# A one-core Flamingo block: key loads in halves, row maxima head by head, mask branch inside the first pass

**Profiler page.** The page is one execution under the profiler, slowest core; times in us unless marked ns, Lnnn a source line. Parts: engine busy times, 40 slices in busy tenths (PEclk is TensorE's granted clock), DMA queues, the critical chain, the costliest instruction groups (busy, mean ns, idle before and its releaser), DMA issues.

```text
span 445.4 us, 10135 instructions
## 1 busy us (share of the span) xinstructions
PE 413.1 (93%) x3747; PEld 239.2 (54%) x3747; DVE 322.2 (72%) x693; ACT 274.3 (62%) x575; POOL 120.8 (27%) x266
## 2 busy tenths in 40 slices
PE   7987999999999999999999999999987999999855
PEld 2525454545554555555555455555544676777644
DVE  3891678677677899888889888888986744527634
ACT  2502556676676777777777677777765666654123
POOL 4814663436332115000011500001150000001732
PEclk9998999999999999999999999999999999999979
DMA  8866924539567741504224040432532364561111
GB/s 284 166 162 127 223 105 100 184 77 323 157 171 240 177 83 38 98 8 93 69 43 97 26 99 11 90 70 40 97 98 64 93 183 138 140 176 55 52 32 36
DMA packets 31806, 50.37 MB, mean 113 GB/s; under 512 B 3612, under 2 KB 20188, under 8 KB 31756
## 3 DMA queue, kind: packets, MB, share of 16 engines
q1 hardware_dynamic: 29684, 47.53, 42.0%
q0 software_dynamic: 768, 1.57, 1.1%
q10 hardware_dynamic: 1304, 0.59, 0.5%
HBM read 36.00 MB, written 13.44 MB: 111 GB/s over the span
## 4 chain that ended last, share of the span: by engine, by line
PE 76%; DVE 10%; issue 3%; DMA 3%; ACT 2%; SPq 2%; another core or an unknown queue 2%; POOL 1%; DVEq 0%; POOLq 0%
PE banks L1491 21%; PE banks L1466 19%; PE banks L1448 15%; DVE chunk_max L1065 4%; PE banks L1538 4%; PE banks L1560 3%; PE banks L1340 3%; DVE chunk_max L1047 3%; PE banks L1334 3%; PE banks L1548 2%; PE banks L1568 1%; DMA ctx_in<-ctxT 1%; ACT probs L910 1%; DVE late L1249 1%
## 5 line engine op out<-in xcount | busy, mean ns | idle before, releaser
L1065 DVE TENSOR_REDUCE chunk_max<-banks 128x1 f32<-128x512 f32 (+1 forms) x390 | 239.7, 665 | 64.1 <-PE banks L1448 62.4
L910 ACT ACTIVATE probs<-banks 128x512 f32<-128x512 f32 x384 | 211.1, 603 | 77.6 <-PE banks L1466 76.5
L1466 PE MATMUL banks<-queries,keys 75*128 75x256 bf16 (+1 forms) x832 | 158.0, 273 | 2.1 <-ACT new_rows L894 0.7
L1448 PE MATMUL banks<-keys,queries 72*128 72x512 bf16 x480 | 144.6, 334 | 2.5 <-DVE chunk_max L1065 1.2
L1466 PEld LDWEIGHTS banks<-queries,keys 75*128 75x128 bf16 (+1 forms) x832 | 71.9, 100 | 73.7 <-issue 15.5
L1491 PE MATMUL banks<-probs,value_t 128*9 128x256 f32 x1536 | 97.5, 380 | 0.2 <-issue 0.2
L1491 PEld LDWEIGHTS banks<-probs,value_t 128*9 128x9 f32 x1536 | 34.7, 90 | 44.7 <-ACT probs L910 11.4
L1448 PEld LDWEIGHTS banks<-keys,queries 72*128 72x128 bf16 x480 | 42.1, 96 | 16.0 <-DVE chunk_max L1065 4.8
L651 POOL COPY value_t<-values 128x384 f32<-128x384 f32 x16 | 8.1, 504 | 113.3 <-PE banks L1491 110.0
L1249 DVE SCALAR_TENSOR_TENSOR late<-late,banks 128x256 f32<-128x256 f32 x35 | 14.6, 417 | 29.1 <-ACT late L934 25.4
L934 ACT ACTIVATE late<-banks 128x256 f32<-128x256 f32 x35 | 13.3, 384 | 28.0 <-PE banks L1560 14.1
(11 more groups left out here) (178 smaller groups left out, 356.3 us busy)
## 6 DMA issues: line engine op xcount, KB each, us to landing
keys<-k_parts SPq DMA_DIRECT2D x48, 300.2 KB
keys<-w SPq DMA_DIRECT2D x19, 384.0 KB, 3.2
slot_x<-ctx_in SPq DMA_DIRECT2D x5, 704.0 KB, 4.3
ctx_in<-ctxT SPq DMA_DIRECT2D x3, 800.5 KB, 11.4
k_parts<-split SPq DMA_DIRECT2D x6, 400.2 KB, 8.4
k_parts<-late SPq DMA_DIRECT2D x6, 400.2 KB, 6.7
queries<-q_parts SPq DMA_DIRECT2D x16, 144.0 KB
w<-w SPq DMA_DIRECT2D x1, 2048.0 KB, 12.2
```

The lines of the kernel that those rows point to most:

```text
L910: nc.scalar.activation(probs[:, s % (HELD * QH), :], ring[ring_bank["scores", n]][:, :], ACT.Exp, scale=SCALE).then_inc(probs_ready, 1)
L1065: nc.vector.reduce_max(dst, src, axis=AX.X).then_inc(chunk_used, 1)
L1448: last = nc.tensor.matmul(dst[:, i * CW[c]:(i + 1) * CW[c]], queries[q][0:ROWS, j, t * P:(t + 1) * P], keys[q][0:ROWS, j, c * BANK:c * BAN ...
L1466: last = nc.tensor.matmul(dst, keys[q][0:KR, j, t * P:t * P + w], queries[q][0:KR, j, :], start=True, stop=not with_mask)
```

**Timings so far.**

| | us |
|---|---|
| median of 3 runs | 444.99 (442.98 to 446.26) |
| profiled execution, own time | 447.18 |
| its span | 445.4 |
| TensorE matmul busy | 413.1 (93%) |
| VectorE busy | 322.2 (72%) |
| ScalarE busy | 274.3 (62%) |
| GpSimd busy | 120.8 (27%) |
| mean granted TensorE clock | 0.984 |

**Computes.**

```python
def _L0_xattn_ref(q, k, v, mask, W_Q, W_K, W_V, W_T):
    Q = split_heads(q @ W_Q)          # (4, 16, 256, 8)
    K = split_heads(k @ W_K)          # (4, 16, 1601, 8)
    V = split_heads(v @ W_V)
    score = jnp.einsum('bhqd,bhkd->bhqk', Q, K) / math.sqrt(d_k)
    score = jnp.where(mask == 0, jnp.float32(-1000000000.0), score)
    attn = jax.nn.softmax(score, axis=-1)
    out = jnp.einsum('bhqk,bhkd->bhqd', attn, V)
    ...
    return out @ W_T
...
x = x + jnp.tanh(g_xattn[0]) * _L0_xattn_ref(_layernorm(x, axis=-1), ctx_1024, ctx_1024, mask, W_Q, W_K, W_V, W_T)
x = x + jnp.tanh(g_ffn[0]) * _L0_ffn_ref(_layernorm(x, axis=-1), w1, w2, router_w)
```

**Modification.** Unit 1's keys and queries are no longer asked for right behind unit 0's, but behind its negated rows, the keys in two halves of two heads, the first half and the queries under a semaphore of their own. The chunks of a unit go head by head; those of unit 1 start at slot 4, two per slot, and from slot 17 on as many per slot as bring the lead back to 12 at the unit's end. The mask compares on VectorE also sum their output per row; two products with one column make the flag of it, between quads 5 and 7, in place of eight over the whole mask. The branch comes right behind the quads; the negated rows' transpose, the last two value groups of batch 0 and now three pieces (K, V, K of batch 1) stand inside it. The other pieces lie in slots 2, 5, 10, 12, 14 and 21.

```diff
-LEAD = 12
+LEAD, CHUNKS_FROM = 12, 4
...
-PIECE_SLOTS = (4, 7, 12, 14, 21)
-PIECES = ([("Q", 0, 0), ("V", 1, 0), ("V", 1, 1), ("Q", 0, 1), ("V", 1, 2), ("V", 1, 3)] + [("K", 1, i) for i in range(CH)]
+PIECE_SLOTS = (2, 5, 10, 12, 14, 21)
+PIECES = ([("K", 1, 0), ("V", 1, 0), ("K", 1, 1), ("K", 1, 2), ("K", 1, 3), ("Q", 0, 0), ("V", 1, 1), ("Q", 0, 1), ("V", 1, 2), ("V", 1, 3)]
...
-AHEAD, AHEAD_COMMON = 7, 2
+AHEAD = 3
...
 def chunk_rows(n):
-    t, r = divmod(n, QH * (CH - 1) + 1)
-    if r < QH * (CH - 1):
-        return t, [r % QH], r // QH
-    return t, list(range(QH)), CH - 1
+    per = CH - 1
+    if n < QT * QH * per:
+        j, r = divmod(n, QT * per)
+        return r // per, [j], r % per
+    return n - QT * QH * per, list(range(QH)), CH - 1
...
+def chunks_ahead(n):
+    if n >= SLOTS:
+        return n + LEAD
+    paired = CHUNKS_FROM + CHUNKS // 2
+    return 2 * max(0, n - CHUNKS_FROM) if n <= paired else CHUNKS + (n - paired) * LEAD // (SLOTS - paired)
...
 def chunks_in(n):
-    first = n + min(LEAD, (n + 1) // 2)
-    last = n + 1 + min(LEAD, (n + 2) // 2)
-    return [g for g in range(first, last) if g < CHUNKS * (B * NQ - 1)]
+    return [g for g in range(chunks_ahead(n), chunks_ahead(n + 1)) if g < CHUNKS * (B * NQ - 1)]
...
             load_queries(0, 0)
-            load_unit(0, 1)
             sp.wait_ge(neg_rows_ready, 1)
             for p in range(1, PARTS):
                 sp.dma_start(queries[0][NEG + p:NEG + p + 1, :, :], neg_rows[p * QH:(p + 1) * QH, :]).then_inc(neg_in, 16)
-            sp.wait_ge(neg_in, 16 * PARTS)
+            sp.dma_start(queries[1][0:ROWS, :, :],
+                         q_parts_dram[1::NQ, :, :, :, 0:S].rearrange("j c p d t -> (c p d) j t")).then_inc(ld_early, 16)
+            for half, done in ((slice(0, QH // 2), ld_early), (slice(QH // 2, QH), ld_unit[1])):
+                for c in range(PARTS):
+                    sp.dma_start(keys[1][c * PARTS * DH:(c + 1) * PARTS * DH, half, :],
+                                 k_parts_dram[0, 1::NQ][half].rearrange("j p d k -> (p d) j k")).then_inc(done, 16)
+            load_unit(0, 2)
             sp.wait_ge(v_ready, CH)
             sp.dma_start(ctx_in[:, 0, :], ctxT[2]).then_inc(ld_ctx[2], 16)
-            load_unit(0, 2)
...
-                nc.vector.tensor_scalar(masked_q[:, t, :], mask_in[:, t, 0:SK], 0, None, ALU.is_equal).then_inc(mask_used, 1)
+                nc.vector.tensor_scalar(masked_q[:, t, :], mask_in[:, t, 0:SK], 0, 0.0, ALU.is_equal, ALU.add,
+                                        accum_out=mask_sum[:, t:t + 1]).then_inc(mask_used, 1)
...
                 nc.vector.reduce_max(chunk_max[:, 0, t, :, c], src[:, :, 0:CW[c]], axis=AX.X).then_inc(quad_used, 1)
+                if i == len(QUADS) - 2:
+                    dve.wait_ge(flag_sum, 1)
+                    nc.vector.tensor_copy(any_masked[:, :], count_bank[0:1, BANK - 1:BANK]).then_inc(flag_ready, 1)
             dve.wait_ge(quad_used, len(QUADS))
             row_maxima(0)
-            dve.wait_ge(flag_sum, 1)
-            nc.vector.reduce_max(most_masked[:, :], count_bank[0:1, :], axis=AX.X).then_inc(flag_step, 1)
-            dve.wait_ge(flag_step, 1)
-            nc.vector.tensor_copy(any_masked[:, :], most_masked[:, :]).then_inc(flag_ready, 1)
...
+                if i == len(QUADS) - 2:
+                    pe.wait_ge(const_ready, 2)
+                    pe.wait_ge(quad_used, i - 1)
+                    pe.wait_ge(mask_used, QT)
+                    for t in range(QT):
+                        count = nc.tensor.matmul(count_bank[0:1, BANK - 1:BANK], ones_col[:, :], mask_sum[:, t:t + 1],
+                                                 start=t == 0, stop=t == QT - 1)
+                    count.then_inc(flag_sum, 1)
                 quad(i)
-            pe.wait_ge(quad_used, len(QUADS) - 1)
-            ...
-            count.then_inc(flag_sum, 1)
-            neg_transpose(0, 0)
-            project_values(0, 2, value_banks[2]).then_inc(v_ready, 1)
-            project_values(0, 3, value_banks[3]).then_inc(v_ready, 1)
-            pe.wait_ge(quad_used, len(QUADS))
-            for n in range(AHEAD_COMMON):
-                project(n, ahead_banks[n]).then_inc(piece_ready, 1)
             pe.wait_ge(flag_ready, 1)
-            masked = pe.value_load(any_masked[0:1, 0:1], min_val=0, max_val=QT * CH * P)
+            masked = pe.value_load(any_masked[0:1, 0:1], min_val=0, max_val=QT * P * SK)
...
-                    if n == 0:
-                        pe.wait_ge(ld_unit[q], 16 * (PARTS + 1) * (u // NQ + 1))
+                    if u == 1 and n == 0:
+                        pe.wait_ge(ld_early, 16 * (PARTS + 1))
+                    elif u == 1 and n == CHUNKS // 2 - 1 or u > 1 and n == 0:
+                        pe.wait_ge(ld_unit[q], 16 * (PARTS + 1) * (u // NQ + 1) - (16 if q == 1 else 0))
...
-                for n in range(AHEAD_COMMON, AHEAD):
+                pe.wait_ge(quad_used, len(QUADS))
+                neg_transpose(0, 0)
+                project_values(0, 2, value_banks[2]).then_inc(v_ready, 1)
+                project_values(0, 3, value_banks[3]).then_inc(v_ready, 1)
+                for n in range(AHEAD):
                     hold(pe, piece_out, n + 1 - len(ahead_banks))
                     project(n, ahead_banks[n % len(ahead_banks)]).then_inc(piece_ready, 1)
                 pe.wait_ge(piece_out, AHEAD)
```

More of the change, by code:

```diff
@@ L278, in block_kernel @@
         ones_row = sb("ones_row", [PARTS, SK], BF16)
-        most_masked = sb("most_masked", [1, 1], FP32)
         any_masked = sb("any_masked", [1, 1], I32)
@@ L283, in block_kernel @@
         ident_neg = sb("ident_neg", [P, P], BF16)
-        ones_col = sb("ones_col", [P, 1], BF16)
+        ones_col = sb("ones_col", [P, 1], FP32)
+        mask_sum = sb("mask_sum", [P, QT], FP32)
         iota_i = sb("iota_i", [P, E], I32)
@@ L420, in block_kernel @@
         mask_used, flag_sum, flag_ready = sem("mask_used"), sem("flag_sum"), sem("flag_ready")
-        flag_step = sem("flag_step")
         gate_step, gates_ready = sem("gate_step"), sem("gates_ready")
+        ld_early = sem("ld_early")
         ld_unit = [sem(f"ld_unit{i}") for i in range(NQ)]
@@ L491, in store_keys @@
             def store_keys(b):
-                sp.wait_ge(row_cut, 2 + CH * b)
+                sp.wait_ge(row_cut, row_piece(piece_after("K", b)))
                 for p in range(PARTS):
@@ L523, in _ @@
                 sp.dma_start(queries[0][NEG + p:NEG + p + 1, :, :], neg_rows[p * QH:(p + 1) * QH, :]).then_inc(neg_in, 16)
-            sp.wait_ge(neg_in, 16 * PARTS)
+            sp.dma_start(queries[1][0:ROWS, :, :],
[5 more added lines that the diff above has]
+            load_unit(0, 2)
             sp.wait_ge(v_ready, CH)
             sp.dma_start(ctx_in[:, 0, :], ctxT[2]).then_inc(ld_ctx[2], 16)
-            load_unit(0, 2)
-            sp.wait_ge(row_cut, 2)
+            sp.wait_ge(row_cut, row_piece(piece_after("Q", 0)))
             for c in range(PARTS):
@@ L537, in begin @@
                     store_keys(1)
-                    sp.wait_ge(piece_ready, piece_after("K", 1))
+                    sp.wait_ge(piece_ready, max(piece_after(kind, 1) for kind in "KV"))
                     sp.dma_start(ctx_in[:, 1, :], ctxT[3]).then_inc(ld_ctx[3], 16)
@@ L1408, in _ @@
                     pe.wait_ge(q_rows_ready, 1)
-                quad(i)
-            pe.wait_ge(quad_used, len(QUADS) - 1)
[L1411 to L1416, removed]
-            count.then_inc(flag_sum, 1)
-            neg_transpose(0, 0)
-            project_values(0, 2, value_banks[2]).then_inc(v_ready, 1)
-            project_values(0, 3, value_banks[3]).then_inc(v_ready, 1)
-            pe.wait_ge(quad_used, len(QUADS))
-            for n in range(AHEAD_COMMON):
-                project(n, ahead_banks[n]).then_inc(piece_ready, 1)
+                if i == len(QUADS) - 2:
[6 more added lines that the diff above has]
+                    count.then_inc(flag_sum, 1)
+                quad(i)
             pe.wait_ge(flag_ready, 1)
-            masked = pe.value_load(any_masked[0:1, 0:1], min_val=0, max_val=QT * CH * P)
+            masked = pe.value_load(any_masked[0:1, 0:1], min_val=0, max_val=QT * P * SK)
             def attention(with_mask):
@@ L1579, in tail_slot @@
                             pe.wait_ge(probs_ready, SLOTS * NQ * b)
-                            pe.wait_ge(chunk_used, chunks_in(SLOTS * NQ * b)[0])
+                            pe.wait_ge(chunk_used, chunks_ahead(SLOTS * NQ * b))
                         if b == B:
```

**Predicted.** A serial chain, mostly not TensorE-limited, was taken to bound the time ahead of the attention, and TensorE the later units. Gain 6.1 - 1.5 - 0.4 = 4.2 us, less a little: 441.2 us, 438.0 to 444.3 in 8 of 10 cases.

**After the run.** Run time went up by 1.8%.

The changed kernel takes 452.58 us (median of 10 runs, 450.49 to 454.75) against 444.72 us for the kernel before (10 runs, 441.56 to 446.26): a ratio of 1.0184, 95% interval 1.015 to 1.0218. It is slower; 441.2 us had been forecast, 438.0 to 444.3.

What follows compares the result with a forecast made beforehand.

Steps and rivals of the forecast that it cites:

- I take 1.5 us as lost there: In unit 0's slots: four pieces (3.5 us) move in, idle time absorbs some, slots 0 to 3 idle DVE; net loss 1.5 us.
- The idle time counted on to absorb them: At unit 0's opening: DVE-bound runs of five reductions (3.09 us) would absorb some of the four moved pieces.
- The early start: Ahead of the attention: unit 0 would start near 41.5 instead of 47.64, 6.1 us earlier.
- 35.9: At the branch: unit 0's negated rows ready at about 35.9 as before, with the branch's 2.82 us under them.
- the 5.5 reckoned: After the branch: TensorE work of 1.31 + 0.88 + 0.89 + 0.88 us, perhaps 1.5 more at the lower clock.
- after each idle stretch: TensorE ahead of the attention: the lower clock follows each idle stretch, perhaps 1.5 us more after the branch.
- the 0.4 us reckoned for it: On the path at 14.6: mask compares that also accumulate would cost 0.4 us.
- carry the difference on: Later units: TensorE-bound, they would carry the shift to the end, 4.2 us less a little.
- The way named as the strongest to no gain: Slots 2 to 5: unit 1's first half or key cuts stall 4 us or more; about 446 us, no separate chance.

**Why the prediction was wrong.**

**The main cause.** The change leaves three projections of later batches ahead of the attention in place of seven, and puts four more into the slots of units 0 to 3, the first four of the 16 stretches of attention. With the old placement put back alone, the changed kernel took 447.91 us (its ratio to the kernel before fell from 1.0184 to 1.0042); with the new placement alone, the kernel before took 454.71 us, 1.0137 times as long. In the traces of the two kernels units 0 to 3 grew by 9.1 us, against 4.2 us that unit 0 starts earlier, and unit 4 starts 4.9 us later.

**The step that failed: "I take 1.5 us as lost there", for the four projections and the empty first slots together.** The measured loss there is 9.1 us. Three terms make up most of it. The four projections cost their own 0.88 us each, 3.5 us; the forecast let idle time absorb part of that, and none of it shows as absorbed. In units 1 to 3 TensorE waited 4.8 us in place of 1.9, 2.9 us more. Of these waits 2.8 us (before 1.2) are for the bank that the projections share: one that comes two slots behind another finds it full and stands idle for 0.6 us until ScalarE has copied it out, and there are two such pairs per unit in place of one. Another 0.8 us, seen with this placement alone, is for a unit's negated maxima from GpSimd, which also cuts those projections. And in unit 0 the clock fell in the stretch from 51 to 55, where products worth 1.84 us took 3.45, 1.6 us more; with the projections of slots 10 and 12 moved to 8 and 11 it did not fall there, and unit 0 took 1.7 us less. These terms come to 8.0 of the 9.1 us; no run takes the rest apart.

That move also took 3.6 us off units 1 to 3, with TensorE's waits down by 3.5. What is left there over the kernel before, 2.5 us, looks like the bare price of three projections (2.6), but it is not: the kernel before has a close pair of its own. With that pair pulled apart too, its units 1 to 3 take 67.8 us against 71.8, so that three projections without close pairs cost 4.0 us, 1.3 each; TensorE's waits differ by 1.0 us of that.

The idle time counted on to absorb them, VectorE-bound runs of 3.09 us at the start of unit 0, was still there afterwards (4.89 and 3.69 us).

**The early start was forecast too large**: 41.5 for the first scores, 43.45 measured. TensorE showed nothing for 4.07 us at the branch, so that its work began at 36.59 in place of 35.9. The value and projection work took 6.2 us in place of the 5.5 reckoned, as the clock stayed at its lower level until 41, and the copy of the last projection on ScalarE, 0.59 us, had been left out. The forecast took the lower clock "after each idle stretch" from a single stretch. And an earlier start is not gain in full: 3.5 us of it are the four projections not yet done. Nor were all of the 4.2 us the change's: in another trace of a kernel with the old start unit 0 began at 46.66, 2.8 us behind the changed kernel.

**What held.** The transfers of unit 1, halved and asked for later, stopped nobody: no wait for them stands in the chain. The mask compares that also accumulate took longer (1.81 us and 0.10 for the read, against 1.20), but the 0.4 us reckoned for it cannot be found: the reductions behind them started at 17.57 us, between the 17.43 and 18.51 of traces with the plain compare. In these two traces the units behind unit 3 did carry the difference on, 4.94 us at unit 4 and 5.23 at unit 13, but with the other sign. As a rule it did not hold: with the projections three slots apart unit 4 started 0.5 us before that of the kernel before, and the last exponential ended 4.6 us behind. The way named as the strongest to no gain, late keys or cuts in slots 2 to 5, was not what happened.

**How the medians come to 7.9 us.** At the last exponential the changed kernel is 6.1 us behind. For the rest there is an argument and no proof: it may lie in how often TensorE's clock falls. The profiled and timed executions of the changed kernel had mean granted clocks of 0.974 to 0.981, the profiled one before 0.984, and the kernel before, in later executions of 443.59 to 450.12 us, 0.976 to 0.988. In one variant a dip of TensorE's busy time at 249 to 252 us (2.06 us busy of 3) was followed by the lower level, and that unit took 23.5 us in place of 19.9; the kernel before has a shallower dip there (2.44 us busy) and keeps the clock. The Trainium skill, page "TensorE: Matmul & The Clock Gate", section "The HAM clock gate", says that the gate runs on a schedule that does not start with the kernel, so that one kernel changes level at different places from run to run. The spread of the kernel before is in line with it, but there are no two traces of one kernel, so no run here shows it. Whether the changed kernel invites more of these falls in its later units, or met more by chance, stays open.

It matters for how far the totals can be trusted. Pulling the one close pair of the kernel before apart made its first units 1.4 us shorter in the trace, and the kernel still measured 1.0136 times as long, as much as with the whole new placement. So the totals alone would not show that the placement is the cause. The stage times do: they give the 9.1 us in units 0 to 3, which less the earlier start of 4.2 are 4.9 of the 7.9 us between the medians.

**What to carry to other kernels.**

Before moving work from a serial prologue into a loop, ask which engine limits the loop; if it is the one that does the work, only the waiting that the prologue loses counts, not the work, and the moved work can bring waits of its own. Here a projection of 0.88 us cost 1.3 us in the loop even well spaced. Give side work that shares one buffer enough distance that the buffer has been emptied by the next use, and look what else is ordered by it: one piece moved by four slots put nine stores of a queue in front of a small transfer that the next unit waited for, and TensorE stood for 6.2 us. A gap between two pieces of one engine in the chain is not its idle time: 1.15 us in the chain were 0.60 us idle, and the engine's own rows of waits show it. Judge a placement by the start times of the stages in the trace before believing its total, and compare such stages over more than one trace: unit 0 of unchanged code began 1.4 us apart in two. A total of 1.4% over four executions was not enough here to tell a placement from where the clock fell.

**What the runs showed of the hardware.**

- A comparison over 128x1601 int32 that also keeps its sum took 1.81 us on VectorE and 0.10 us more to read the sum; without it 1.20 us.
- TensorE's branch past a large block of its program showed 2.82 us without an instruction where it came in the middle of the work, and 4.07 us where it came right behind the quads; in the last 1.93 us of these it waited for nothing that the profile shows.
- Nine small transfers in a row from SyncE took 5.76 us to issue in the changed kernel and 6.73 with the projections four slots apart, and the transfers behind them started that much later.
- A dip in TensorE's work to 2.44 us of 3 left the clock alone in one trace; a dip to 2.06 us of 3 at the same place was followed by the lower level from 252 to 259 in another.
- Executions of one and the same kernel, of 443.59 to 450.12 us, had mean granted clocks of 0.976 to 0.988.
